# Two routed low-rank layers on one core: the first three weight loads in halves of 64 partitions on two queues

**Profiler page.** How to read it: one execution, slowest core, us unless ns; L and a number is a source line. 1 busy time by engine, 2 the same in 40 slices (tenths; PEclk the granted TensorE clock), 3 DMA queues, 4 the chain that set the end, 5 groups by cost and what they waited for, 6 DMA issues and landing times.

```text
span 71.9 us, 1122 instructions
## 1 busy us (share of the span) xinstructions
PE 68.2 (95%) x399; PEld 59.3 (83%) x399; DVE 51.1 (71%) x127; ACT 32.8 (46%) x59; POOL 10.9 (15%) x15
## 2 busy tenths in 40 slices
PE   5989999999999999999999999999999999999950
PEld 2268999999999999999888878977888888888940
DVE  0070779479999999999999864695979342089920
ACT  5254675589989992694545035030033170000050
POOL 4000000000000000000000029950000599200000
PEclk9999999999999999999999999999999999999999
DMA  0999999970000000000000000000000000009875
GB/s 8 301 267 392 399 400 425 433 302 23 0 0 0 0 5 0 0 0 9 0 0 0 0 0 0 0 5 0 0 0 0 0 9 0 0 0 374 324 290 180
DMA packets 3173, 7.45 MB, mean 104 GB/s; under 512 B 608, under 2 KB 992, under 8 KB 2912
## 3 DMA queue, kind: packets, MB, share of 16 engines
q1 hardware_dynamic: 3168, 7.38, 27.4%
HBM read 5.28 MB, written 2.10 MB: 103 GB/s over the span
## 4 chain that ended last, share of the span: by engine, by line
PE 91%; DMA 4%; ACT 1%; issue 0%
PE ps L507 25%; PE ps L509 24%; PE ps L508 24%; PE ps L625 5%; PE ps L629 4%; PE ps L628 4%; DMA s<-in_s 4%; PE ps L595 2%; PE ps L605 2%; ACT s_h L256 1%; PE ps L607 1%; ACT xt L316 1%
## 5 line engine op out<-in xcount | busy, mean ns | idle before, releaser
L196 POOL TENSOR_TENSOR xt<-xt,s 128x512 f32<-128x512 f32 x8 | 10.1, 1291 | 50.1 <-DVE gated L406 50.1
L331 DVE TENSOR_TENSOR s_l<-s,s_h 128x1024 fp32r<-128x1024 f32 (+5 forms) x11 | 10.0, 932 | 3.1 <-ACT s_h L256 3.0
L252 ACT COPY s<-ps 128x512 f32<-128x512 f32 x8 | 4.7, 587 | 15.0 <-PE ps L509 15.0
L507 PE MATMUL ps<-cw,xt_h 128*128 128x272 f32 x32 | 9.3, 289 | 0.0
L508 PE MATMUL ps<-cw,xt_h 128*128 128x272 f32 x32 | 9.2, 288 | 0.0
L509 PE MATMUL ps<-cw,xt_l 128*128 128x272 f32 x32 | 9.2, 287 | 0.0
L421 DVE SCALAR_TENSOR_TENSOR xt<-ps,bias,xt 128x512 f32<-128x512 f32 x7 | 5.0, 748 | 3.4 <-PE ps L509 3.4
L256 ACT CAST s_h<-s 128x256 fp32r<-128x256 f32 (+4 forms) x7 | 4.5, 668 | 4.0 <-DMA s<-in_s 3.9
L508 PEld LDWEIGHTS ps<-cw,xt_h 128*128 128x128 f32 x32 | 6.0, 189 | 0.0
L507 PEld LDWEIGHTS ps<-cw,xt_h 128*128 128x128 f32 x32 | 6.0, 188 | 0.0
L509 PEld LDWEIGHTS ps<-cw,xt_l 128*128 128x128 f32 x32 | 6.0, 188 | 0.0
(11 more groups left out here) (121 smaller groups left out, 170.6 us busy)
## 6 DMA issues: line engine op xcount, KB each, us to landing
xt<-in_xt SPq DMA_DIRECT2D x2, 1024.0 KB, 9.5
out<-xt SPq DMA_DIRECT2D x7, 256.0 KB, 2.0
s<-in_s SPq DMA_DIRECT2D x2, 516.0 KB, 6.0
m2b<-in_m2b SPq DMA_DIRECT2D x1, 512.0 KB, 7.2
s<-in_s SPq DMA_DIRECT2D x1, 324.0 KB, 4.7
m<-in_m SPq DMA_DIRECT2D x1, 272.0 KB, 7.4
s<-in_s SPq DMA_DIRECT2D x1, 260.0 KB, 2.7
s<-in_s SPq DMA_DIRECT2D x1, 256.0 KB, 2.8
```

The costliest lines, as they stand in the source:

```text
L196: nc.gpsimd.tensor_tensor(result[:, h, j, :], result[:, h, j, :], terms[:, n, :], ALU.add).then_inc(x_plus, 1)
L252: nc.scalar.copy(terms[:, n, :], ps[:, bank, :]).then_inc(term_out, 1)
L331: return nc.vector.tensor_tensor(out, whole, hi.bitcast(f32), ALU.subtract)
L507: nc.tensor.matmul(out, lhs[0], rhs[0], start=start, stop=False, skip_group_check=again)
```

**Starting point.**

| what | before |
|---|---|
| median of 3 runs | 74.14 us (73.6 to 74.15) |
| the profiled execution's own time | 73.65 us |
| its span, first to last instruction | 71.9 us |
| TensorE (PE) products | 68.2 us, 95% of the span |
| weight loads of TensorE (PEld) | 59.3 us, 83% |
| VectorE (DVE) | 51.1 us, 71% |
| ScalarE (ACT) | 32.8 us, 46% |
| mean granted clock of TensorE | 1.000 |

**Computes.**

```python
def layer(x, W, Wr, A, B, bias_of_logits, b):     # 1024 tokens, 512 features, 8 experts, rank 16
    logits = x @ Wr.T + bias_of_logits
    gates = softmax over the two largest logits, 0 elsewhere
    h = einsum('td,erd->ter', x, A)
    return x @ W.T + b + 2.0 * einsum('ter,te,eor->to', h, gates, B)

y = layer(x, cond W, Wr, A, B, 5.0 * one_hot(itok), 0)
out = x + layer(y, ffn W_base, W_router, A, B, 0, b_base)
```

**Modification.** The first three loads of the stage 1 weights (both pieces of chunk 0, the first piece of chunk 1) are each cut at partition 64. SyncE issues the lower halves in their old places. ScalarE issues the three upper halves on its own queue, ahead of its first cast. Both halves count on the same semaphore, so the waits on these three loads want 32 where they wanted 16. All later loads are as they were.

```diff
--- before.py
+++ after.py
@@ -56,6 +56,8 @@
           (0, 1, 2, BANK_C22[0], 0, HT), (1, 0, 3, BANK_C12[1], 0, HT), (1, 0, 1, BANK_C11[1], 0, HT),
           (1, 1, 3, BANK_C22[1], 0, HT), (1, 1, 1, BANK_C21[1], 0, Q), (1, 1, 1, BANK_LAST, Q, HT)]
 LAST_TWO = len(FINALS) - 2
+
+BOTH = 3
 LANG_BIAS = 5.0
 WARMUPS = 7
 
@@ -160,13 +162,17 @@
         stored = sem("stored")
         dve_step = sem("dve_step")
 
+        def landed(n):
+            return 32 if n < BOTH else 16
+
         block = ctx.enter_context(nc.Block())
 
         @block.sync
         def _(sp):
 
             for n, (k, a, b) in enumerate(S1_LOADS):
-                sp.dma_start(s1[:, k, a:b], s1_d[k, :, a:b]).then_inc(in_s1[n], 16)
+                p = P // 2 if n < BOTH else P
+                sp.dma_start(s1[0:p, k, a:b], s1_d[k, 0:p, a:b]).then_inc(in_s1[n], 16)
             sp.dma_start(m2b, m2b_d).then_inc(in_m2b, 16)
             sp.dma_start(m1[:], m1_d).then_inc(in_m1, 16)
             sp.dma_start(ids[:], ids_d).then_inc(in_ids, 16)
@@ -251,8 +257,10 @@
                 act.wait_ge(term_done, n + 1)
                 nc.scalar.copy(terms[:, n, :], ps[:, bank, :]).then_inc(term_out, 1)
 
+            for n, (k, a, b) in enumerate(S1_LOADS[:BOTH]):
+                act.dma_start(s1[P // 2:P, k, a:b], s1_d[k, P // 2:P, a:b]).then_inc(in_s1[n], 16)
             for n, k, a, b in S1_CASTS:
-                act.wait_ge(in_s1[n], 16)
+                act.wait_ge(in_s1[n], landed(n))
                 nc.scalar.copy(s1_h[:, k, a:b], s1[:, k, a:b]).then_inc(s1_hi, 1)
             act.wait_ge(in_m2b, 16)
             for k in range(0, KC, 2):
@@ -421,11 +429,11 @@
                 nc.vector.scalar_tensor_tensor(result[:, h, j, a:b], ps[:, bank, a:b], bias[:, j:j + 1],
                                                result[:, h, j, a:b], ALU.add, ALU.add).then_inc(z_out, 1)
 
-            dve.wait_ge(in_s1[0], 16)
+            dve.wait_ge(in_s1[0], landed(0))
             nc.vector.tensor_copy(s1_h[:, 0, RA:RA + P], s1[:, 0, RA:RA + P]).then_inc(s1_first, 1)
             dve.wait_ge(s1_first, 1)
             for m, (n, k, a, b) in enumerate(S1_CASTS):
-                dve.wait_ge(in_s1[n], 16)
+                dve.wait_ge(in_s1[n], landed(n))
                 dve.wait_ge(s1_hi, m + 1)
                 b = max(b, RA + P)
                 lo(s1_l[:, k, a:b], s1[:, k, a:b], s1_h[:, k, a:b]).then_inc(s1_lo, 1)
```

**After the run.** The kernel now needs 3.4% more time.

The changed kernel took 76.74 us (median, 75.87 to 77.38) against 73.77 us for the kernel before in the same comparison; the ratio is 1.034, 95% interval 1.0295 to 1.0389. It is slower by 3.4%, about 2.5 us. The traced execution took 76.16 us, its span is 74.4 us where it was 71.9.

The account below looks back on a forecast made before the run. TensorE was taken to bound the kernel, so only its first product's start and early holes could change. A first cast at most 0.12 us earlier and an unmoved third load gave about 0.1 us gain: 74.0 us, between 73.1 and 75.1.

Parts of the forecast that it names:

- perhaps 0.2 us sooner: First load of the stage 1 weights: with its bytes on two queues it lands perhaps 0.2 us sooner, half of one issue.
- about 0.43 us each: SyncE's queue: it still issues as many transfers, at about 0.43 us each; ScalarE's three issues were counted at 0.43 us too.
- the sum: First cast at most 0.12 us before 3.42 us, third load about where it was: a gain of about 0.1 us.
- where it said: Third load, the gate of the second chunk's products: expected about where it was, its cast having started at 6.37 us.
- ScalarE's table load: ScalarE before its first cast: the 1.28 us table load goes behind three issues of 0.43 us and ends at 3.30 us.
- Nothing shows that two queues raise that rate: DMA engines in the second and third slices: 301 and 267 GB/s, already busy, with no rise expected from two queues.
- the rivals: Two other outcomes: table load in front, 75.0 us; faster slices, about 73.4 us. Chances: 0.27 slower, 0.21 faster by over 1%.
- The slower way that was named: ScalarE's table load stays in front, its halves issue 1.27 us after SyncE's: 75.0 us; chance 0.27 of over 1% slower.
- The faster way: Two queues lift the slices towards 395 GB/s, third load 0.6 us sooner: about 73.4 us; chance 0.21 of over 1% faster.

**Why the prediction was wrong.**

The main cause: halves of 64 partitions on two queues land later than the whole loads did, the first load at 3.98 us instead of 3.42, the second at 5.17 us, where nothing had waited for it before. TensorE gets its data later, and it worked on most of the first chunk at about half its pace. With 11 products of constants instead of 7, so that the pace took no part, the changed loads still cost 2.4% (ratio 1.024, interval 1.014 to 1.034) of the measured 3.4% (1.0295 to 1.0389). The rest, about 1.0%, is put down to the pace. That share is a difference of two ratios whose intervals overlap, and the trace of the changed kernel divides the loss another way (end of this section); that the pace itself costs time is shown apart from the loads, below.

- **The first load "perhaps 0.2 us sooner": this step failed.** It landed at 3.98 us instead of 3.42. The estimate took half of one issue off. In fact a half of 130 KB took 2.7 us (ScalarE's) and 3.2 us (SyncE's) from issue to landing, the whole load of 260 KB 2.7 us; with both halves in flight, half the bytes landed no sooner. With only the first load halved and 11 products of constants, so that the pace took no part, the kernel took 0.8% longer (1.005 to 1.012). Halves are not the only way to make this load late: left whole, it landed at 4.00 us with the whole second load issued beside it on ScalarE's queue, and at 3.98 us with the halves of the second and third beside it. These traces have another transfer in flight from the start; that sharing the DMA engines is the reason is not shown.
- **Issues of "about 0.43 us each": this term was mis-sized.** Issues of halves took 0.55 to 0.59 us on SyncE and 0.56 to 0.87 on ScalarE. With all halves on SyncE alone they took as long (0.54 to 0.60 us), while two whole loads issued at the same time on the two queues took 0.38 and 0.39 us, and halves by columns, with all 128 partitions, 0.38 to 0.46. So the 64 partitions lengthen an issue, not the second queue. They lengthen the next one too: a whole load issued right behind a half took 0.56 to 0.59 us in six traces. Why is not settled here.
- **The second load was left out of the sum.** The prediction watched the first and third. The third landed where it said (6.43 us after 6.37), but the second landed at 5.17 us, and its products could not start. With the first load left whole, the second and third halved and 11 products of constants, the kernel took 1.8% longer (1.011 to 1.026). The first load was late there as well, so this is not the share of the second load alone.
- **ScalarE's table load: the order was right, the size off.** It went behind the three issues, as forecast, but ended at 4.15 us instead of 3.30, because those issues took 2.11 us together and not 1.29. The first cast started 0.19 us after its data. With one issue on ScalarE the table load was over at 2.60 us, and the first load was late all the same, so this is a small part.
- **"Nothing shows that two queues raise that rate" held for halves:** 276 and 257 GB/s from 2 to 4 and 4 to 6 us, after 292 and 303. The Trainium skill, in "DMA: Bandwidth & Descriptors", section "Issuing engines are not separate DMA queues", says that transfers run and interleave on the same 16 DMA engines whichever engine starts them. The trace of the changed kernel agrees, with rates that did not rise. With whole loads on two queues the same stretches showed 334 and 353 GB/s in one execution, but with the loads of the kernel before and five products of constants they showed 308 and 369, so this is no sign of the second queue.
- **TensorE's pace was in neither the sum nor the rivals.** In both kernels the seven products of constants, of 512 columns, came every 0.43 us until about 3.9 us, the level of 1.2 GHz. In the trace of the kernel before, the record of the granted clock begins with 1.00 at 3.68 us, while the last of them ran; an idle 0.22 us followed, and the real products of 392 columns came every 0.18 us, the level of 2.4 GHz. In the trace of the changed kernel that record begins only at 9.20 us: after an idle 0.91 us most of the first chunk's products came every 0.33 us, still the level of 1.2 GHz. So TensorE had not fallen back; it had not yet risen when its constants ran out. Why it had in one trace and not in the other, with the same seven products, is not shown. The views of the profile print a granted clock of 1.00 ahead of the first record too, so there only the durations show the pace. The kernel before with two constants fewer, its loads untouched, idled 1.02 us, stayed at the slow pace until about 7.2 us and took 2.1% longer (1.010 to 1.032). With four constants more in the changed kernel they came closer together from about 4.6 us on, and the full pace outlasted an idle 1.56 us. With only the first load halved, three of four executions took 75.9 to 76.2 us, the traced one at the slow pace, and one 74.01; with 11 products of constants all ten took 74.08 to 74.97, which is a gain on the three and none on the one. The Trainium skill, in "TensorE: Matmul & The Clock Gate", section "What's actually happening", has the throttled state as the default that activity releases. The traces agree: in each the constants came every 0.43 us first, and the faster pace followed.
- **The slower way that was named is not what happened.** It had the table load in front of ScalarE's issues and 75.0 us. The median was 76.74 us, above the range's upper end of 75.1.
- **The faster way was priced too high.** It counted 0.7 us for a third load that lands 0.6 us sooner, but TensorE's weight loads had waited only 0.24 us for that load's cast, so it could give little more than that there (an estimate from this row). It did not come about.

How the loss divides stays open. In the trace of the changed kernel the third load was there at 6.43 us and cast by 7.57, and the 14 products from 5.63 to 10.01 us took 4.38 us, which at 0.18 us each are 2.5. By this trace the pace took 1.9 of the 2.8 us by which the second chunk is late, and the late loads 0.9. By the times with 11 products of constants the loads took the larger share. But in the trace of that kernel the second load landed at 6.43 us, with loads that are the same, instead of 5.17; why is not shown.

**What to carry to other kernels.**

Before cutting a load to make it land sooner, look at what a smaller load on the same queue takes from issue to landing: here 130 KB took no less than 260 KB, and the cut delayed the load behind it. Check each load up to the first full stage, also those that nothing waits for yet. Where products of constants bridge the time to the first data, their number has to be set again for every change of that time, and the products' durations, not the granted clock of the views, show whether the faster pace had come before they ran out.

**What was not expected of the hardware.**

An issue of 64 partitions took 0.53 to 0.60 us on SyncE's queue. One of 128 partitions, with the same bytes or more, mostly took 0.38 to 0.43, but 0.56 to 0.59 right behind one of 64, and 0.66 and 0.79 once each. The products of constants began at the slow pace in every trace. Where the faster pace had come before they ran out (at 3.6 to 4.6 us), the real products came at the full pace, after idle times of up to 1.56 us. Where it had not, idle times of 0.50 to 1.02 us were followed by the slow pace until 7.2 to 9.7 us. Landings also move from execution to execution with unchanged loads: the third load landed at 6.37 us in one trace of the kernel before and at 5.42 us in the trace of that kernel with two constants fewer.
